# Attention kernel: bias terms of the projections contracted over 128 rows padded with zeros

## The chip, the core and the metric

One Trainium2 chip; the kernel runs on one of its cores. The metric is the device time of the whole program in microseconds (us). The engines are TensorE (PE, with its weight loads PEld), VectorE (DVE), ScalarE (ACT), GpSimd (POOL) and SyncE (SP, which here only issues DMAs). Each runs its own program in order and waits on semaphores.

## What is computed

A cross attention with 16 heads of 16 columns, a residual and a normalisation, then an expert layer. Cut to what matters here:

```python
def reference(x, ctx_1024, Wq, bq, Wk, bk, Wv, bv, gamma, beta, gate_weight, w1, b1, w2, b2):   # x, ctx: (16, 256, 256)
    def attention(encoded, decoded):
        q = decoded @ Wq.T + bq
        k = encoded @ Wk.T + bk
        v = encoded @ Wv.T + bv
        # 16 heads of 16 columns each
        attn = jax.nn.softmax(jnp.einsum('bhqd,bhkd->bhqk', q, k), axis=-1)
        z = jnp.einsum('bhqk,bhkd->bhqd', attn, v).reshape(B, Sq, D)
        return layernorm(z + decoded) * gamma + beta
    x = x + attention(ctx_1024, layernorm(x))
    ...
    return x + experts(layernorm(x))        # 8 experts, hidden 1024, gated by a rank over all logits
```

## The kernel before

The program has two stages, `attention` and `experts`. `attention` goes over the 16 batches of 256 tokens; each engine has a `body(b, live)` that `over_batches` (line 153) runs for every b, unrolled at both ends and a loop between. In body b the heads of batch b are worked off (two halves h of eight heads j) while the projections of batch n = b + 1 and the tail of batch b - 1 and b - 2 are done in between. The order on each engine is written out by hand in its body.

Every product of the projections is made from a high and a low part of each operand (fp32r), so `three` (line 579) issues three matmuls (high by high, high by low, low by high) for each of two chunks of 128 rows, 256 columns wide. To these six it appends the bias as a seventh matmul of the same accumulation. For q and k the bias is `qk_bias`, eight rows (high and low parts of the two biases in their two halves), as weights, and a column of `pick`, which selects two of the eight rows, spread over 256 columns, as the moving operand. For v it is `one`, two rows of ones, as weights and `v_bias`, two rows, moving. `project(n, h)` (line 593) makes one half of q and of k in the PSUM bank `turn`; `values(n)` (line 601) makes v for two blocks of 128 tokens there. So a batch has three such places on PE, each with two bias matmuls: `project(n, 0)` at (h, j) = (0, 4), `values(n)` at (0, 7), `project(n, 1)` at (1, 1). All of these matmuls are recorded at line 583.

Around them, for one head: PE makes scores three heads ahead (`score`, line 608, recorded at 615), DVE takes the negative maximum two heads ahead (`minus_max`, line 497), ACT makes the exponentials (`exp`, line 382), PE turns them (`turn_probs`, line 618, recorded at 623), DVE copies them out of PSUM (`keep_turned`, line 503), and PE multiplies four heads at a time with v (`attend`, line 634). A score waits until the exponential that used its PSUM bank before is done.

For a half of q and k, ACT copies the high part out of `turn` to `qk_hi` (`qk_high`, recorded at line 393), and DVE makes the low part `qk_lo` (line 512). SP then issues five DMAs that stack the heads of the half into `qk_stk[h]` (`stack`, line 208). `qk_high` waits not only for the projection but also, since the DMAs read `qk_hi`, for the five stacking DMAs of the half before (line 392):

```python
wait(act, qk_full, 2 * n + h + 1)
wait(act, stacked[1 - h], 16 * STACK_DMAS * (n + h))
act.activation(qk_hi[:], turn, ACT.Copy).then_inc(qk_hi_ready, 1)
```

`norm_z` (line 514; its last operation is at 522) makes the normalised z of a half of the batch on DVE. SP's body is, in this order: load x of batch b + 2, store z of the second half of batch b - 1 (`store_z`), load it again in the other layout (`load_z`, which waits for the store to land), load the context of batch b + 2, `stack(b + 1, 0)`, `stack(b + 1, 1)`, store and load z of the first half of batch b.

At the start POOL fills constants: `gate_raw`, the two `qk_stk` (128 x 4096 each), `one`, parts of `v`, `stats`, `power`, and then raises `const_set`, for which SP's loads of x and of the context and PE wait. DVE splits the weights and biases and writes `pick`, `v_bias` and `qk_bias`.

Of the kernel before, what the change touches and what calls it, by code (L numbers as in the profile page):

```python
# [11 lines left out]
F32 = mybir.dt.float32  # L12
F32R = mybir.dt.float32r
I32 = mybir.dt.int32
ALU = mybir.AluOpType
# [3 lines left out]
P = 128  # L19
B, S, D = 16, 256, 256  # L20
HEADS = 16
DH = D // HEADS
KC = D // P
# [17 lines left out]
def wait(eng, sem, value):  # L41

    if isinstance(value, int) and value <= 0:
        return
    eng.wait_ge(sem, value)
# [11 lines left out]
def attention(nc, ctx, io, keep):  # L57

    x1, x2T_hi, x2T_lo, logits, ident, psum, stages, raw_loaded = keep

    def sb(name, shape, dt=F32):
        return ctx.enter_context(nc.sbuf_tensor(name, shape, dt))

    def sem(name):
        return ctx.enter_context(nc.semaphore(name))
# [9 lines left out]
    beta = sb("beta", [P, TB, D])  # L75
    b_qk = sb("b_qk", [P, 2, KC])
    b_parts = sb("b_parts", [P, 2, 2, KC], F32R)
    qk_bias = sb("qk_bias", [4 * KC, P], F32R)
    v_bias = sb("v_bias", [2, D], F32R)
    pick = sb("pick", [4 * KC, 2 * KC], F32R)  # L80
    one = sb("one", [2, 1], F32R)
    tiny = sb("tiny", [P, 1])

    ctx_raw = sb("ctx_raw", [P, KC, S])
# [45 lines left out]
    back = psum[:, 7, :].rearrange("p (c q) -> p c q", c=2)  # L130
# [2 lines left out]
    w_loaded, b_loaded, x_loaded, ctx_loaded, t_loaded = (sem(n) for n in ("w_loaded", "b_loaded", "x_loaded", "ctx_loaded", "t_loaded"))  # L133
    stacked = [sem(f"stacked{h}") for h in range(2)]
    z_stored = [sem(f"z_stored{h}") for h in range(2)]
    bias_split, b_parts_set, bias_turned, bias_set, tiny_set = (sem(n) for n in (
        "bias_split", "b_parts_set", "bias_turned", "bias_set", "tiny_set"))
    gate_set, const_set, in_root_done, after_root_done, xb_ready, x1_ready, v_pos_done, v_ready, ctx_hi_done, ctx_ready = (sem(n) for n in (
        "gate_set", "const_set", "in_root_done", "after_root_done", "xb_ready", "x1_ready", "v_pos_done", "v_ready", "ctx_hi_done", "ctx_ready"))
    exp_done, xT_hi_ready, qk_hi_ready, zT_ready, xres_ready, u_ready, xhat2_ready, xhat_ready, x2T_hi_ready, lgT_ready = (sem(n) for n in (  # L140
# [5 lines left out]
    s_full, probsT_full, pv_full, z_full, xT_full, qk_full, v_full, x2T_full, lgT_full, lg_full = (sem(n) for n in (  # L146
        "s_full", "probsT_full", "pv_full", "z_full", "xT_full", "qk_full", "v_full", "x2T_full", "lgT_full", "lg_full"))
# [112 lines left out]
    @block.gpsimd  # L260
    def _(pool):
        pool.memset(gate_raw, 0.0).then_inc(gate_set, 1)
        for h in range(2):
            pool.memset(qk_stk[h][:].bitcast(F32), 0.0)
        pool.memset(one[:].bitcast(F32), 1.0)
# [196 lines left out]
    def _(dve):  # L462
# [14 lines left out]
        v_hi, v_lo, v_low = u[0:2, 1, :], xhat2[0:2, 0, :], xhat2[0:2, 1, :]  # L477
        dve.tensor_copy(split[0], b_qk[:])
        dve.tensor_copy(v_hi.bitcast(F32R), u[0:2, 0, :])
        dve.tensor_tensor(pick[:], ident[0:4 * KC, 0:2 * KC], ident[0:4 * KC, 2 * KC:4 * KC], ALU.add).then_inc(bias_split, 1)  # L480
        dve.wait_ge(tiny_set, 1)
        dve.tensor_scalar(tiny[:], tiny[:], 1e-30, None, ALU.mult).then_inc(tiny_set, 1)
        dve.wait_ge(bias_split, 1)
# [2 lines left out]
        dve.wait_ge(bias_split, 2)  # L486
        dve.tensor_scalar(v_low, v_lo, ident[0:2, 1:2], None, ALU.mult).then_inc(bias_split, 1)
        dve.wait_ge(bias_split, 3)
        dve.scalar_tensor_tensor(v_bias[:], v_hi, ident[0:2, 0:1], v_low, ALU.mult, ALU.add)
        dve.wait_ge(bias_turned, 1)  # L490
        dve.tensor_copy(qk_bias[:], back[0:4 * KC, 0, 0:P]).then_inc(bias_set, 1)
        dve.wait_ge(const_set, 1)

        def minus_max(at):
# [77 lines left out]
    def _(pe):  # L572
# [6 lines left out]
        def three(out, terms, bias_term=()):  # L579

            flat = [(a[i], m[j]) for a, m in terms for i, j in ((0, 0), (0, 1), (1, 0))] + list(bias_term)
            for i, (a, m) in enumerate(flat):
                last = pe.matmul(out, a, m, start=(i == 0), stop=(i == len(flat) - 1))
            return last
# [8 lines left out]
        def project(n, h):  # L593
            wait(pe, ctx_ready, n + 1)
            half = slice(h * P, (h + 1) * P)
            three(turn[:, 0, :], [((w_hi["q"][:, c, half], w_lo["q"][:, c, half]), (xT_hi[:, c, :], xT_lo[:, c, :])) for c in range(KC)],
                  [(qk_bias[:], pick[:, h:h + 1].to_broadcast([4 * KC, S]))])
            three(turn[:, 1, :], [((w_hi["k"][:, c, half], w_lo["k"][:, c, half]), (ctx_hi[:, c, :], ctx_lo[:, c, :])) for c in range(KC)],
                  [(qk_bias[:], pick[:, KC + h:KC + h + 1].to_broadcast([4 * KC, S]))]).then_inc(qk_full, 1)

        def values(n):
            for i in range(TB):
                tok = slice(i * P, (i + 1) * P)
                last = three(turn[:, i, :], [((ctx_hi[:, c, tok], ctx_lo[:, c, tok]), (w_hi["v"][:, c, :], w_lo["v"][:, c, :])) for c in range(KC)],
                             [(one[:].to_broadcast([2, P]), v_bias[:])])
            last.then_inc(v_full, 1)

        def score(b, h, j):
# [37 lines left out]
        def body(b, live):  # L646
            p, p2, p3, n = b - 1, b - 2, b - 3, b + 1
            for h in range(2):
                for j in range(UH):
# [11 lines left out]
                    if (h, j) == (0, 4) and live(1):  # L661
                        wait(pe, xT_lo_ready, n + 1)
                        project(n, 0)
                    if (h, j) == (0, 7) and live(1):
                        wait(pe, qk_lo_ready, 2 * n + 1)
                        values(n)
                    if (h, j) == (1, 1) and live(1):
                        wait(pe, v_raw_ready, n + 1)
                        project(n, 1)
# [417 lines left out]
def build(nc, io):  # L1087
    with ExitStack() as ctx:
        x1 = ctx.enter_context(nc.sbuf_tensor("x1", [P, TILES, D], F32))
        x2T_hi = ctx.enter_context(nc.sbuf_tensor("x2T_hi", [P, KC, TOKENS], F32R))  # L1090
        x2T_lo = ctx.enter_context(nc.sbuf_tensor("x2T_lo", [P, KC, TOKENS], F32R))
        logits = ctx.enter_context(nc.sbuf_tensor("logits", [P, TILES, E], F32))
        ident = ctx.enter_context(nc.sbuf_tensor("ident", [P, P], F32))

        stages = [ctx.enter_context(nc.sbuf_tensor(f"stage{i}", [P, KC * H], F32)) for i in range(2)]
        psum = ctx.enter_context(nc.psum_tensor("psum", [P, 8, 512], F32))
        ident_zero = ctx.enter_context(nc.semaphore("ident_zero"))
        raw_loaded = ctx.enter_context(nc.semaphore("raw_loaded"))
        keep = (x1, x2T_hi, x2T_lo, logits, ident, psum, stages, raw_loaded)
        with nc.Block() as block:  # L1100
            @block.gpsimd
            def _(pool):
                pool.memset(ident[:], 0.0).then_inc(ident_zero, 1)
                pool.wait_ge(ident_zero, 1)
                pool.affine_select(out=ident[:], in_=ident[:], compare_op=ALU.not_equal, fill=1.0, base=0,
                                   pattern=[[-1, P]], channel_multiplier=1)
        with ExitStack() as part:
            attention(nc, part, io, keep)
        with ExitStack() as part:
            experts(nc, part, io, keep)  # L1110
# [46 lines left out]
```

## Time and profile before

| | us |
|---|---|
| median of 3 runs | 2005.53 |
| lowest, highest | 2004.92, 2008.13 |
| the profiled execution | 2002.05 |
| its span, first to last instruction | 2000.3 |
| PE busy (matmuls) in the span | 1897.0 (95%) |
| DVE busy | 1152.6 (58%) |
| ACT busy | 688.5 (34%) |
| POOL busy | 390.3 (20%) |

Times in the trace count from the start of the span. The attention lies before about 495 us, the experts behind 545 us. A row of the view in order of time shows the start, the length, the engine, the line, the operation with output and inputs, how many instructions were merged into it, and in brackets how long the engine was idle before it and what ended that. Matmul ends are modelled, so distances between starts say more than lengths. PEclk is the clock that TensorE was granted, as a share of full speed (1.00 is 2.4 GHz, 0.50 is 1.2 GHz).

### The profile page before, as it was taken

Reading aid. Unit: us, or ns where it says so; the run is one execution under the profiler, and the core shown is the slowest. Engines: PE = TensorE matmul, PEld = TensorE weight load, DVE = VectorE, ACT = ScalarE, POOL = GpSimd, SP = SyncE. Lnnn points to the kernel's source line nnn. Section 1 sums busy time; section 2 is a strip of 40 time slices with the busy share of each in tenths; the row PEclk is TensorE's granted clock in tenths of the full one; section 3 lists DMA queues with packets and bytes.
Section 4 is the critical chain, followed back from the end, with each engine's and each line's share of the span. In section 5 each row is a group of like instructions: output and inputs, shape, how many; then the busy total and the mean of one; then the engine's idle time right before and its main releaser. Section 6 shows DMA issues by size and latency. Waiting matters only on the chain.

```text
span 2000.3 us, 37132 instructions
## 1 busy us (share of the span) xinstructions
PE 1897.0 (95%) x12939; PEld 1662.9 (83%) x12939; DVE 1152.6 (58%) x2280; ACT 688.5 (34%) x1301; POOL 390.3 (20%) x681
## 2 busy tenths in 40 slices
PE   4999999998499999999999999999999999999998
PEld 3776777776288989999999999999999999999997
DVE  4888888888377564444444444454444444444444
ACT  2667766766322222222222222222222222222222
POOL 4354555554300031100110110011011001100000
PEclk9999999999599999999999999999999999999999
DMA  4665656664100110010000001000100100000000
GB/s 86 87 93 85 92 87 98 81 92 62 54 2 0 42 44 1 0 43 1 0 21 22 1 0 42 1 0 0 43 1 0 42 1 0 0 1 12 21 21 32
DMA packets 75833, 65.53 MB, mean 33 GB/s; under 512 B 38138, under 2 KB 66916, under 8 KB 73700
## 3 DMA queue, kind: packets, MB, share of 16 engines
q1 hardware_dynamic: 75748, 64.40, 17.9%
q8 instruction: 53, 0.87, 0.2%
q14 instruction: 32, 0.26, 0.1%
HBM read 30.72 MB, written 8.39 MB: 20 GB/s over the span
## 4 chain that ended last, share of the span: by engine, by line
PE 71%; DVE 1%; ACT 0%; issue 0%; DVEq 0%; ACTq 0%
PE psum L1028 35%; PE psum L1015 35%; DVE stage L971 0%; DVE h_lo L919 0%; ACT h_raw L851 0%; PE psum L1055 0%; DVE h_hi L917 0%; PE psum L1075 0%; DVE x L927 0%; DVE w_lo L891 0%; ACT w_hi L843 0%; PE psum L1065 0%; DVE bit L965 0%; DVE x L993 0%; DVE tried L967 0%
## 5 line engine op out<-in xcount | busy, mean ns | idle before, releaser
L851 ACT ACTIVATE h_raw<-psum,b 128x512 f32<-128x512 f32 x512 | 351.9, 687 | 1085.9 <-PE psum L1015 1085.9
L917 DVE CAST h_hi<-h_raw 128x512 fp32r<-128x512 f32 x512 | 223.1, 436 | 692.1 <-ACT h_raw L851 689.0
L1028 PE MATMUL psum<-w_hi,h_hi 128*128 128x256 f32 x2048 | 575.8, 281 | 1.8 <-DVE h_lo L919 1.8
L1028 PE MATMUL psum<-w_hi,h_lo 128*128 128x256 f32 x2048 | 575.0, 281 | 0.0
L1028 PE MATMUL psum<-w_lo,h_hi 128*128 128x256 f32 x2048 | 574.5, 281 | 0.0
L1015 PE MATMUL psum<-x2T_hi,w_hi 128*128 (+1 forms) x1024 | 409.4, 400 | 4.9 <-DVE w_lo L891 4.9
L1028 PEld LDWEIGHTS psum<-w_lo,h_hi 128*128 128x128 f32 x2048 | 390.7, 191 | 19.0
L1028 PEld LDWEIGHTS psum<-w_hi,h_hi 128*128 128x128 f32 x2048 | 384.5, 188 | 26.1 <-DVE h_lo L919 3.9
L1015 PE MATMUL psum<-x2T_lo,w_hi 128*128 (+1 forms) x1024 | 405.1, 396 | 0.0
L1015 PE MATMUL psum<-x2T_hi,w_lo 128*128 (+1 forms) x1024 | 399.0, 390 | 0.0
L1028 PEld LDWEIGHTS psum<-w_hi,h_lo 128*128 128x128 f32 x2048 | 384.4, 188 | 0.0
L919 DVE TENSOR_TENSOR h_lo<-h_raw,h_hi 128x512 fp32r<-128x512 f32 x512 | 358.5, 700 | 17.7
L828 POOL CAST w_hi<-stage 128x512 fp32r<-128x512 f32 x56 | 46.1, 823 | 1098.7 <-PE psum L1028 936.3
L1015 PEld LDWEIGHTS psum<-x2T_hi,w_lo 128*128 128x128 f32 x1024 | 192.9, 188 | 44.4
L382 ACT ACTIVATE probs<-psum,neg_max 128x256 f32<-128x256 f32 x512 | 212.3, 483 | 37.3 <-DVE neg_max L497 32.4
L1015 PEld LDWEIGHTS psum<-x2T_hi,w_hi 128*128 128x128 f32 x1024 | 192.8, 188 | 29.7 <-DVE w_lo L891 5.3
L1015 PEld LDWEIGHTS psum<-x2T_lo,w_hi 128*128 128x128 f32 x1024 | 194.9, 190 | 21.1
L503 DVE TENSOR_SCALAR stage<-psum 128x512 f32<-128x512 f32 x256 | 175.3, 685 | 61.9 <-PE psum L623 61.7
L623 PE MATMUL psum<-ident,probs 128*128 128x128 f32 x1024 | 164.6, 284 | 14.2 <-ACT probs L382 11.3
L497 DVE TENSOR_REDUCE neg_max<-psum 128x2 f32<-128x512 f32 x256 | 174.0, 680 | 1.2 <-PE psum L615 1.0
L623 PEld LDWEIGHTS psum<-ident,probs 128*128 128x128 f32 x1024 | 112.5, 142 | 57.0 <-ACT probs L382 30.3
L615 PE MATMUL psum<-qk_stk 128*128 128x256 f32 x512 | 125.7, 328 | 18.7 <-ACT probs L382 18.6
(154 smaller groups left out, 1494.4 us busy)
## 6 DMA issues: line engine op xcount, KB each, us to landing
qk_stk<-qk_hi SPq DMA_DIRECT2D x32, 256.0 KB, 4.6
qk_stk<-qk_hi SPq DMA_DIRECT2D x64, 128.0 KB, 5.7
qk_stk<-qk_lo SPq DMA_DIRECT2D x64, 128.0 KB, 6.1
stage<-in_w1T SPq DMA_DIRECT2D x8, 1024.0 KB, 5.0
stage<-in_w2T SPq DMA_DIRECT2D x8, 1024.0 KB, 7.1
x<-in_x SPq DMA_DIRECT2D x16, 256.0 KB, 2.7
ctx_raw<-in_ctxT SPq DMA_DIRECT2D x16, 256.0 KB, 3.5
z_rows<-z SPq DMA_DIRECT2D x32, 128.0 KB, 3.5
```

Of the source, the lines that this page charges most:

```text
L382: last = act.activation(probs[j % PROBS][:, c, :], scores[SCORE_BANK[k]][:, c, :], ACT.Exp, bias=neg_max[:, k, c:c + 1])
L497: dve.tensor_reduce(neg_max[:, k, :], scores[SCORE_BANK[k]], AX_X, ALU.max, negate=True).then_inc(max_done, 1)
L503: dve.tensor_scalar(probsT[j], turned[j % 2], 0.0, None, ALU.max).then_inc(probsT_ready, 1)
L615: last = pe.matmul(scores[SCORE_BANK[k]][:, c, :], qk_stk[h][:, j, 0, c * P:(c + 1) * P], qk_stk[h][:, j, 1, :], start=True, stop=True)
L623: last = pe.transpose(turned[j % 2][:, c, i * P:(i + 1) * P], probs[j % PROBS][:, i, c * P:(c + 1) * P], ident[:])
L828: pool.tensor_copy(hi, raw).then_inc(w_hi_done, 1)
L851: act.activation(h_raw[j % 2][:], h_bank[j % HB], ACT.Gelu_apprx_tanh, bias=b1_now[s][:, j:j + 1]).then_inc(gelu_done, 1)
L917: dve.tensor_copy(h_hi[j % HN][:], h_raw[j % 2][:]).then_inc(h_hi_done, 1)
L919: dve.tensor_tensor(h_lo[j % HN][:], h_raw[j % 2][:], h_hi[j % HN][:].bitcast(F32), ALU.subtract).then_inc(h_split, 1)
L1015: last = pe.matmul(h_bank[j % HB], a, m, start=(i == 0), stop=(i == len(terms) - 1))
L1028: last = pe.matmul(y_bank[y][:, c, :], a[j % HN][:, tok], m[s][:, j, :], start=(j == 0 and i == 0 and c % 2 == 0), stop=(j == JC - 1 and i ...
```

## The change

The operands of the bias matmuls get 128 rows. `qk_bias` and `v_bias` are filled with zeros by two memsets on POOL, which stand behind the memset of `gate_raw` and ahead of those of `qk_stk`; the second one raises `bias_zero`, and DVE waits for that before it writes rows 0 and 1 of `v_bias` and rows 0 to 7 of `qk_bias`. `pick` is made from all 128 rows of the identity (its rows from 8 on are zero), `one` is 128 rows of ones. The 96 bias matmuls (64 for q and k, 32 for v) then contract over 128 rows, at the same 256 columns. Nothing else is changed; the order on every engine is that of before.

```diff
-    qk_bias = sb("qk_bias", [4 * KC, P], F32R)
-    v_bias = sb("v_bias", [2, D], F32R)
-    pick = sb("pick", [4 * KC, 2 * KC], F32R)
-    one = sb("one", [2, 1], F32R)
+    qk_bias = sb("qk_bias", [P, P], F32R)
+    v_bias = sb("v_bias", [P, D], F32R)
+    pick = sb("pick", [P, 2 * KC], F32R)
+    one = sb("one", [P, 1], F32R)
...
         pool.memset(gate_raw, 0.0).then_inc(gate_set, 1)
+        pool.memset(qk_bias[:].bitcast(F32), 0.0)
+        pool.memset(v_bias[:].bitcast(F32), 0.0).then_inc(bias_zero, 1)
         for h in range(2):
             pool.memset(qk_stk[h][:].bitcast(F32), 0.0)
...
-        dve.tensor_tensor(pick[:], ident[0:4 * KC, 0:2 * KC], ident[0:4 * KC, 2 * KC:4 * KC], ALU.add).then_inc(bias_split, 1)
+        dve.tensor_tensor(pick[:], ident[:, 0:2 * KC], ident[:, 2 * KC:4 * KC], ALU.add).then_inc(bias_split, 1)
...
-        dve.scalar_tensor_tensor(v_bias[:], v_hi, ident[0:2, 0:1], v_low, ALU.mult, ALU.add)
+        dve.wait_ge(bias_zero, 1)
+        dve.scalar_tensor_tensor(v_bias[0:2, :], v_hi, ident[0:2, 0:1], v_low, ALU.mult, ALU.add)
         dve.wait_ge(bias_turned, 1)
-        dve.tensor_copy(qk_bias[:], back[0:4 * KC, 0, 0:P]).then_inc(bias_set, 1)
+        dve.tensor_copy(qk_bias[0:4 * KC, :], back[0:4 * KC, 0, 0:P]).then_inc(bias_set, 1)
...
-                  [(qk_bias[:], pick[:, h:h + 1].to_broadcast([4 * KC, S]))])
+                  [(qk_bias[:], pick[:, h:h + 1].to_broadcast([P, S]))])
...
-                  [(qk_bias[:], pick[:, KC + h:KC + h + 1].to_broadcast([4 * KC, S]))]).then_inc(qk_full, 1)
+                  [(qk_bias[:], pick[:, KC + h:KC + h + 1].to_broadcast([P, S]))]).then_inc(qk_full, 1)
...
-                             [(one[:].to_broadcast([2, P]), v_bias[:])])
+                             [(one[:].to_broadcast([P, P]), v_bias[:])])
```

## Rows read from the trace of the kernel before

**Rows 1.** Windows, attention: stretch, length, busy per engine, clock, DMA share, GB/s.
```profile
45.00:495.00 450.00, 412.62 (x3462) 322.75 (x3461) 388.92 (x716) 306.18 (x727) 227.05 (x470) 0.99 0.62 88
```

**Rows 2.** In order of time, PE, `project(n, 0)` of one batch.
```profile
252.85 0.28 PE L583 MATMUL psum<-xT_lo,wq_hi 128*128 128x256 f32 x1
252.97 0.28 PE L583 MATMUL psum<-xT_hi,wq_lo 128*128 128x256 f32 x1
253.18 0.37 PE L583 MATMUL psum<-pick,qk_bias 8*128 8x256 f32 x1
...
253.82 0.28 PE L583 MATMUL psum<-ctx_hi,wk_lo 128*128 128x256 f32 x1
...
254.18 0.28 PE L583 MATMUL psum<-ctx_hi,wk_lo 128*128 128x256 f32 x1
...
254.69 0.66 PE L623 MATMUL psum<-ident,probs 128*128 128x128 f32 x4
```

**Rows 3.** Waits, 60 to 480 us: who for whom, us, times, longest.
```profile
ACT qk_hi L393 <- DMA qk_stk<-qk_hi: 37.2, 14, 3.7
```

**Rows 4.** In order of time, ACT, second `qk_hi` of four batches.
```profile
178.07 0.60 ACT L393 ACTIVATE qk_hi<-psum 128x512 fp32r<-128x512 f32 x1 [2.92 <-DMA qk_stk<-qk_hi]
...
208.71 0.60 ACT L393 ACTIVATE qk_hi<-psum 128x512 fp32r<-128x512 f32 x1 [2.51 <-DMA qk_stk<-qk_hi]
...
267.17 0.60 ACT L393 ACTIVATE qk_hi<-psum 128x512 fp32r<-128x512 f32 x1 [2.56 <-DMA qk_stk<-qk_hi]
...
442.60 0.60 ACT L393 ACTIVATE qk_hi<-psum 128x512 fp32r<-128x512 f32 x1 [2.49 <-DMA qk_stk<-qk_hi]
```

**Rows 5.** In order of time, PE, behind `project(n, 1)` of that batch.
```profile
265.76 0.37 PE L583 MATMUL psum<-pick,qk_bias 8*128 8x256 f32 x1
...
267.48 0.65 PE L643 MATMUL psum<-ident,zT 128*128 128x128 f32 x4
268.55 0.66 PE L623 MATMUL psum<-ident,probs 128*128 128x128 f32 x4 [0.43 <-ACT probs L382]
270.25 0.51 PE L615 MATMUL psum<-qk_stk 128*128 128x256 f32 x2 [1.04 <-ACT probs L382]
...
272.81 0.66 PE L623 MATMUL psum<-ident,probs 128*128 128x128 f32 x4
```

**Rows 6.** In order of time, DVE, the same batch and the one before.
```profile
244.25 0.69 DVE L503 TENSOR_SCALAR stage<-psum 128x512 f32<-128x512 f32 x1 [0.61 <-PE psum L623]
...
253.71 0.42 DVE L522 TENSOR_TENSOR z<-psum,z_inv 128x256 f32<-128x256 f32 x1
...
266.76 0.69 DVE L503 TENSOR_SCALAR stage<-psum 128x512 f32<-128x512 f32 x1 [1.02 <-PE psum L623]
...
273.50 0.69 DVE L503 TENSOR_SCALAR stage<-psum 128x512 f32<-128x512 f32 x1 [0.64 <-PE psum L623]
```

**Rows 7.** In order of time, SP, store of z and first stacking DMA.
```profile
254.39 0.40 SPq L223 DMA_DIRECT2D z_rows<-z  x1
...
258.10 0.58 SPq L213 DMA_DIRECT2D qk_stk<-qk_hi  x1
```

**Rows 8.** In order of time, PE, the same transposes in three other batches.
```profile
92.39 0.66 PE L623 MATMUL psum<-ident,probs 128*128 128x128 f32 x4 [1.60 <-ACT probs L382]
...
121.04 0.66 PE L623 MATMUL psum<-ident,probs 128*128 128x128 f32 x4 [1.16 <-ACT probs L382]
...
179.45 0.66 PE L623 MATMUL psum<-ident,probs 128*128 128x128 f32 x4 [0.79 <-ACT probs L382]
```

**Rows 9.** Windows behind two of these waits; the clock is the third from last.
```profile
182.05:185.46 3.41, 3.41 (x25) 1.81 (x24) 1.53 (x3) 2.94 (x8) 1.27 (x1) 0.50 0.80 119
...
93.30:96.70 3.40, 3.40 (x24) 2.05 (x23) 2.85 (x6) 3.17 (x8) 1.63 (x2) 0.50 0.52 91
```

**Rows 10.** In order of time, POOL and DVE, the start.
```profile
1.78 0.31 POOL L262 MEMSET stage<- 128x256 f32 x1 [0.29 <-POOLq L1100]
...
6.15 3.12 DVE L468 CAST wq_hi<-stage 128x512 fp32r<-128x512 f32 x1 [6.15 <-DMA stage<-in_gateT]
```

More of the change, by code:

```diff
@@ L135, in attention @@
     z_stored = [sem(f"z_stored{h}") for h in range(2)]
-    bias_split, b_parts_set, bias_turned, bias_set, tiny_set = (sem(n) for n in (
-        "bias_split", "b_parts_set", "bias_turned", "bias_set", "tiny_set"))
+    bias_zero, bias_split, b_parts_set, bias_turned, bias_set, tiny_set = (sem(n) for n in (
+        "bias_zero", "bias_split", "b_parts_set", "bias_turned", "bias_set", "tiny_set"))
     gate_set, const_set, in_root_done, after_root_done, xb_ready, x1_ready, v_pos_done, v_ready, ctx_hi_done, ctx_ready = (sem(n) for n in (
```

## The prediction

> **What bounds the kernel now.** I read the windows by stage first. The change touches only the attention, 45 to 495 us of the span, 15 batches in steady state; there TensorE (PE) is busy 413 of 450 us, at a mean clock of 0.99 [rows 1]. That looks like a stage bound by PE. The view of waits speaks against it: ScalarE (ACT), at line 393 (`qk_hi`), waits 37.2 us in 14 waits, one per batch, for the DMAs that stack the heads [rows 3]. So I followed one batch round.
>
> The second `qk_hi` of a batch starts at 267.17, 208.71, 178.07 or 442.60 us, each when the DMA lands [rows 4]. The eight periods from 208.71 to 442.60 average 29.24 us. From such a start the chain is this. ACT does exp, a normalisation and exp again; PE waits for the first exp at 268.55 and for the second at 270.25 [rows 5]. From 270.25 PE works through to the transposes at 272.81 [rows 5], which VectorE (DVE) awaits and gets at 273.50 [rows 6]: 6.33 us after the `qk_hi`. From there DVE works without a gap until it makes z: in the batch before, from its wait that ends at 244.25 to line 522 at 253.71, 9.46 us [rows 6]. Then z is stored at 254.39, reloaded, the next context is loaded, and the first of five stacking DMAs goes out at 258.10 [rows 7]; the last one lands when ACT starts at 267.17: 13.46 us after line 522. The three parts sum to 29.25 us, which is the period. This ring (DMA, ACT, a short piece of PE, DVE, DMA) sets the time of a batch, and **no bias matmul lies on it**. They all lie beside it, between 252 and 266.1 us, while the DMA part of the ring runs. The last one starts at 265.76 and takes 0.37 [rows 5], so it is done about 1 us before ACT starts.
>
> **The change part by part.**
>
> *The 96 bias matmuls.* Matmuls of 128 rows follow each other at 0.12 us (252.85 to 252.97) [rows 2]. The one of 8 rows starts 0.21 after its neighbour; from that neighbour at 252.97 to the third full matmul behind the bias, at 253.82, it is 0.85 us, where four steps of 0.12 would be 0.48: 0.37 saved. At the end of a projection it is 254.18 to 254.69, 0.51 for two steps, 0.27 saved [rows 2]. So 0.64 us per projection, three of them (q and k twice, v once) in a batch: 1.9 us of PE per batch, 29 us over 15 batches. The bounds are 0 (rows don't matter, the distance has another cause) and these 1.9; I take 1.9, because the full matmuls in the same accumulation stand next to it with the same 256 columns.
>
> The Trainium skill, in "TensorE: Matmul & The Clock Gate", section "LDWEIGHTS (loading the stationary operand)", says that the time of a weight load goes with its columns and not with its rows, so 32 rows cost what 128 do. Taken for the whole matmul, that rule makes this term 0 and the forecast the time of before; the distances in rows 2 speak against it.
>
> *What the 1.9 us is worth.* DVE has gaps in this stretch for it to shrink, the last of 1.02 us at 266.76 [rows 6], so PE gets ahead and finishes the second q and k projection 1.9 us earlier, and DVE nearly as much. Then both stand before the DMA landing, which has not moved: its issue at 258.10 follows the store and reload of z, and needs of PE only what was finished well before. So the exp at 268.55 and everything behind it starts when it did. The gain on the path is 0 in these batches.
>
> *What is late next.* The 1.9 us becomes PE idle time in one place. After the z transposes at 267.48 PE now waits 0.43 us for the exp, works 0.66, and waits another 1.04 [rows 5]. Behind the change the first wait is 0.43 + 1.9 = 2.3, with the second 3.4. This place is delicate. In the batch whose first wait was 0.79 us (before 179.45) [rows 8] the granted clock was at its lower level, 0.50 of full or 1.2 GHz, from 182.05 to 185.46 [rows 9], right in the piece of PE work that belongs to the ring. That batch took 208.71 - 178.07 = 30.64 us [rows 4], 1.40 more than 29.24. Another, with a first wait of 1.60 (before 92.39) [rows 8], was at the lower level from 93.30 on [rows 9]. A third, with 1.16 (before 121.04) [rows 8], kept its clock, and so did those with 0.43 or near it: two drops of that length in 450 us give just the 0.99 of rows 1. So two of the three batches with a first wait of 0.8 to 1.6 us dropped, and after the change nearly all have over 2.
>
> The Trainium skill says in the same page, section "HAM oscillation — how this bites in real kernels", that an engine which waits between bursts of matmuls goes back to the lower clock again and again, in every turn of the loop. By that rule all 12 batches that have no drop yet would get one, 12 x 1.40 = 16.8 us, where I count 10; the two drops of rows 9 agree with it, the wait of 1.16 in rows 8 doesn't.
>
> I take 10 further drops of 12 at 1.40 = **+14.0 us**. One drop costs between 0 (it falls into the wait itself) and 2.56, the whole ring piece 270.25 to 272.81 once more [rows 5]; I take 1.40, the only one measured from period to period.
>
> *The start.* Two memsets more on GpSimd (POOL): one of 128x256 takes 0.31 us [rows 10], both under 0.6. DVE's first cast takes 3.12 us while POOL fills its tiles [rows 10], so up to 0.6 us of it may be on the path; the SP loads behind `const_set` have slack. DVE's new wait for `bias_zero` is for a memset ahead of the 7 us of `qk_stk` and is free; `pick` on 128 rows keeps its columns. Against that the very first projection runs at the lower clock (as all of PE does there), where 0.64 is about 1.3 us (an estimate, twice), and its stacking DMA starts that much earlier, as nothing else holds it yet. Net -0.7, and at the other end, after batch 14, where ACT waits for PE and not for a DMA, some -0.3: **-1 us** together.
>
> *Sum.* +14.0 - 1.0 = +13.0 on the profiled execution's 2002.05 us, 2015.0. That execution is 3.5 us below the median of 2005.53, so I forecast **2018.5**. The experts, which follow, are unchanged.
>
> **The rivals.**
>
> *Hidden, and the clock holds (no change).* PE saves its 1.9 us per batch, waits them out, and the clock stays up, or the matmuls get no shorter at all (the change doesn't do what it says). For it: the batch with 1.16 us that kept its clock [rows 8]. Against it: waits of 0.79 and 1.60, shorter than those to come, brought two drops. Time: 2005.5 - 1 = 2004.5.
>
> *Faster, the ring gives way.* If a landing follows PE more than I think (a queue that starts earlier, DVE ahead through the whole batch), part of the 1.9 us comes through. All of it in 15 batches would be 29 us, 1976; a third, 1995. For it: PE's 413 of 450 busy, and the first `qk_hi` and the v copy of each batch that do wait for PE. Against: the ring closes at 29.25 without a bias matmul, in all 14 batches.
>
> *Slower, from the clock* is the forecast itself; it decides at the drops per batch: 3 or fewer of 12 would be within the measurement. A harder form, where the lower level lasts through a second stretch, costs 12 x 2.56 = 31 us: 2035.
>
> **How the numbers follow.** The forecast has 0.63, its own range 2009 (a few cheap drops) to 2031. Hidden has 0.23, faster 0.12, the harder form 0.02. A range of 2002 to 2031 takes in the forecast and the hidden case and leaves out the faster case and the harder form, 0.14, and a little more for sizes. A measurement of this kernel can tell about 0.2%, 4 us, from no change: faster 0.12, same 0.24 (hidden, and a forecast with hardly any drops), slower 0.64.
>
> **What would show it.** In the changed profile: full matmuls and bias matmuls at the same 0.12 us; the second `qk_hi` still waiting for the DMA in 14 batches, now over 4 us instead of 2.56 [rows 4]; PE waiting over 2 us for the exp behind the z transposes; a granted clock of 0.50 after that wait in most batches, with periods near 30.5 us, and 29.2 where it holds. The forecast is wrong if the periods go below 29 (the ring was not what I say) or stay at 29.2 with the clock at 1.00 (the longer wait does no harm).

## The result and the profile after

The changed kernel takes 2017.79 us (median of 6 runs, 2015.58 to 2019.24), the kernel before 2005.22 (median of 6, 2002.76 to 2008.13): a ratio of 1.0061 with a 95% interval from 1.0049 to 1.0074. It is slower, 12.6 us by the medians, where 2018.5 was forecast with a range of 2002 to 2031. The profiled execution of the changed kernel has a span of 2016.0 us, 15.7 more than that of before; that execution of before took 2002.05 us, 3 us less than its median, so what follows explains 15.7 us and not 12.6.

| us | before | after |
|---|---|---|
| median | 2005.22 | 2017.79 |
| span of the profiled execution | 2000.3 | 2016.0 |
| PE busy | 1897.0 | 1878.4 |
| mean granted clock | 0.987 | 0.973 |

So PE has 19 us less to do and the program takes 16 us more. Lines have moved by two or three: 393 is now 395 (`qk_hi`), 503 is 506, 522 is 525, 583 is 586, 615 is 618, 623 is 626, 643 is 646.

The projection, in order of time, PE, the end of `project(n, 1)` of one batch and what follows it (it answers to rows 2 and 5):

```profile
268.87 0.28 PE L586 MATMUL psum<-xT_hi,wq_lo 128*128 128x256 f32 x1
268.99 0.27 PE L586 MATMUL psum<-pick,qk_bias 128*128 128x256 f32 x1
269.10 0.28 PE L586 MATMUL psum<-ctx_hi,wk_hi 128*128 128x256 f32 x1
...
269.69 0.28 PE L586 MATMUL psum<-ctx_hi,wk_lo 128*128 128x256 f32 x1
269.81 0.27 PE L586 MATMUL psum<-pick,qk_bias 128*128 128x256 f32 x1
269.92 0.60 PE L626 MATMUL psum<-ident,probs 128*128 128x128 f32 x4
...
271.27 0.65 PE L646 MATMUL psum<-ident,zT 128*128 128x128 f32 x4
274.38 0.66 PE L626 MATMUL psum<-ident,probs 128*128 128x128 f32 x4 [2.46 <-ACT probs L384]
276.08 0.51 PE L618 MATMUL psum<-qk_stk 128*128 128x256 f32 x2 [1.04 <-ACT probs L384]
...
277.10 1.04 PE L593 MATMUL psum<-ident,xhat 128*128 128x128 f32 x4
278.07 1.94 PE L637 MATMUL psum<-stage,v 128*32 128x256 f32 x16
279.94 0.92 PE L626 MATMUL psum<-ident,probs 128*128 128x128 f32 x4
```

The bias matmuls now start 0.12 us behind their neighbour (268.87, 268.99, 269.10), where it was 0.21 and 0.30. The time won turns up behind the z transposes (271.27) as a wait: 2.46 us for the exp, where it was 0.43. And the four transposes at 277.10, which took 0.53 from start to start in the kernel before, take 0.97, the sixteen matmuls behind them 1.87: PE works at half the clock. The windows of the changed kernel (stretch, length, busy time of PE, PEld, DVE, ACT, POOL, clock, DMA share, GB/s):

```profile
45.00:495.00 450.00, 384.02 (x3326) 315.63 (x3325) 374.71 (x684) 293.62 (x698) 219.14 (x457) 0.94 0.61 85
...
277.11:280.52 3.41, 3.41 (x25) 1.81 (x24) 1.40 (x3) 2.81 (x7) 0.12 (x1) 0.50 0.84 125
304.42:311.25 6.83, 5.60 (x32) 3.84 (x32) 4.45 (x8) 6.19 (x15) 2.93 (x4) 0.50 0.38 57
```

The mean clock of the attention falls from 0.99 [rows 1] to 0.94, which is about 0.06 x 450 / 0.5 = 54 us at 0.50, where before had two stretches of 3.4. By the clock in the trace it dropped in 12 of the 14 batches, 10 more than before: seven times for 3.41 us and five times for 6.83. The second `qk_hi` of a batch, in order of time, ACT (it answers to rows 4):

```profile
61.21 0.60 ACT L395 ACTIVATE qk_hi<-psum 128x512 fp32r<-128x512 f32 x1 [2.82 <-DMA qk_stk<-qk_hi]
...
242.46 0.60 ACT L395 ACTIVATE qk_hi<-psum 128x512 fp32r<-128x512 f32 x1 [3.98 <-DMA qk_stk<-qk_hi]
...
273.00 0.60 ACT L395 ACTIVATE qk_hi<-psum 128x512 fp32r<-128x512 f32 x1 [3.87 <-DMA qk_stk<-qk_hi]
...
303.69 0.60 ACT L395 ACTIVATE qk_hi<-psum 128x512 fp32r<-128x512 f32 x1 [3.99 <-DMA qk_stk<-qk_hi]
...
335.19 0.60 ACT L395 ACTIVATE qk_hi<-psum 128x512 fp32r<-128x512 f32 x1 [4.28 <-DMA qk_stk<-qk_hi]
...
457.83 0.60 ACT L395 ACTIVATE qk_hi<-psum 128x512 fp32r<-128x512 f32 x1 [3.81 <-DMA qk_stk<-qk_hi]
...
487.50 0.60 ACT L395 ACTIVATE qk_hi<-psum 128x512 fp32r<-128x512 f32 x1 [2.94 <-DMA qk_stk<-qk_hi]
```

It still waits for the stacking DMAs, in all 14 batches that did before and now in a fifteenth (487.50). The seven periods from 242.46 to 457.83 average 30.77 us, where before had 29.24. Where the ring grew is seen on DVE, in order of time (it answers to rows 6):

```profile
250.33 0.69 DVE L506 TENSOR_SCALAR stage<-psum 128x512 f32<-128x512 f32 x1 [2.37 <-PE psum L626]
259.69 0.42 DVE L525 TENSOR_TENSOR z<-psum,z_inv 128x256 f32<-128x256 f32 x1
...
270.55 0.69 DVE L506 TENSOR_SCALAR stage<-psum 128x512 f32<-128x512 f32 x1 [0.29 <-PE psum L626]
```

From `qk_hi` at 242.46 to DVE's wait that ends at 250.33 it is 7.87 us (6.33 before), from there to line 525 at 259.69 9.36 (9.46 before), from there to the next `qk_hi` at 273.00 13.31 (13.46 before). The DVE and DMA parts of the ring are what they were; the piece with PE in it, and that alone, has grown by 1.54.

### The profile page after: what moved, and what is told of

Same layout as the page of the kernel before. It is cut to its first block, busy times and chain, and to the rows that moved or that the text cites. A ratio compares the mean times of both kernels' runs of the same rounds, so it can differ in the third digit from the quotient of the medians.

```text
span 2016.0 us, 37135 instructions
## 1 busy us (share of the span) xinstructions
PE 1878.4 (93%) x12939; PEld 1664.8 (83%) x12939; DVE 1154.8 (57%) x2280; ACT 687.7 (34%) x1301; POOL 390.5 (19%) x683
## 4 chain that ended last, share of the span: by engine, by line
PE 71%; DVE 1%; ACT 0%; issue 0%; DVEq 0%; ACTq 0%
PE psum L1031 35%; PE psum L1018 35%; DVE stage L974 0%; DVE h_lo L922 0%; ACT h_raw L854 0%; PE psum L1058 0%; DVE h_hi L920 0%; PE psum L1078 0%; DVE x L930 0%; DVE w_lo L894 0%; ACT w_hi L846 0%; PE psum L1068 0%; DVE bit L968 0%; DVE x L996 0%; DVE tried L970 0%
## 5 line engine op out<-in xcount | busy, mean ns | idle before, releaser
L626 PE MATMUL psum<-ident,probs 128*128 128x128 f32 x1024 | 169.2, 290 | 47.5 <-ACT probs L384 45.9
L626 PEld LDWEIGHTS psum<-ident,probs 128*128 128x128 f32 x1024 | 118.9, 146 | 87.2 <-ACT probs L384 70.3
L618 PE MATMUL psum<-qk_stk 128*128 128x256 f32 x512 | 130.0, 338 | 19.5 <-ACT probs L384 14.7
```

The lines of the kernel that those rows point to most:

```text
L618: last = pe.matmul(scores[SCORE_BANK[k]][:, c, :], qk_stk[h][:, j, 0, c * P:(c + 1) * P], qk_stk[h][:, j, 1, :], start=True, stop=True)
L626: last = pe.transpose(turned[j % 2][:, c, i * P:(i + 1) * P], probs[j % PROBS][:, i, c * P:(c + 1) * P], ident[:])
```

## The experiments

The theory to test: the padding does make PE faster; the stacking DMAs set the period and hide that; what is left of it is a longer wait of PE, in which the clock falls, and the fall costs on the ring. The rivals: the padded rows lower the clock themselves, or some other part (the start, the waits of other engines, contention) makes the loss.

**Filling the wait.** The changed kernel, with work put into PE's wait whose result is overwritten:

```diff
+    FILL = 17
...
+        def fill(b):
+            wait(pe, probsT_ready, head(b, 1, 4) - 1)
+            for i in range(FILL):
+                pe.matmul(turned[0][:, 0, :], w_hi["q"][:, 0, 0:P], w_hi["k"][:, 0, :], start=True, stop=True)
...
+                    if live(0) and (h, j) == (1, 4):
+                        fill(b)
                     if live(0):
                         turn_probs(b, h, j)
```

> The changed kernel with 17 more matmuls of 128 rows by 256 columns per batch on PE (34.. us of work over the program: 17 x 0.12 = 2.0 us per batch), put into its wait between the z transposes and the transposes that wait for the exp; their result is overwritten. Theory A (the longer wait of PE lets the clock fall, the stacking DMAs set the period): the wait is filled, the clock stays at 1.00 in the attention, the period returns from 30.7 to 29.2 us and the time to about 2004, though PE has more to do. Theory B (the padded rows themselves pull the clock down or cost time): nothing returns, 2018 or, with 2 us more per batch, up to 2045. Theory C (the loss is at the start or outside the batches): 2018.

It took 2009.85 us (profiled 2002.43), 1.0011 times before with an interval from 0.9997 to 1.0024: not distinguishable from the time of before, with 272 matmuls more, though 2004 was expected. The windows of the profiled execution, three batches in a row:

```profile
208.00:237.00 29.00, 26.51 (x244) 22.25 (x243) 25.60 (x47) 19.92 (x48) 15.65 (x33) 1.00 0.64 90
237.00:266.00 29.00, 26.30 (x243) 22.05 (x242) 25.58 (x47) 20.13 (x48) 14.55 (x30) 1.00 0.64 90
266.50:297.00 30.50, 27.74 (x242) 23.07 (x242) 25.59 (x47) 20.33 (x49) 16.08 (x35) 0.94 0.60 86
```

Its second `qk_hi` in order of time, ACT, round the same three:

```profile
207.79 0.60 ACT L396 ACTIVATE qk_hi<-psum 128x512 fp32r<-128x512 f32 x1 [3.92 <-DMA qk_stk<-qk_hi]
...
237.16 0.60 ACT L396 ACTIVATE qk_hi<-psum 128x512 fp32r<-128x512 f32 x1 [4.13 <-DMA qk_stk<-qk_hi]
...
266.49 0.60 ACT L396 ACTIVATE qk_hi<-psum 128x512 fp32r<-128x512 f32 x1 [4.10 <-DMA qk_stk<-qk_hi]
...
296.89 0.60 ACT L396 ACTIVATE qk_hi<-psum 128x512 fp32r<-128x512 f32 x1 [3.67 <-DMA qk_stk<-qk_hi]
```

Two batches with the clock at 1.00 take 29.37 and 29.33 us, the one with a drop 30.40. Five batches still drop here, so the fill was a little short. This execution is one of the two fastest of ten; those at the median have a mean clock of 0.982 where it has 0.987, so presumably they have a few drops more. What follows is that the period goes with the clock, at the same padded matmuls.

**Less work, no padding.** The kernel before without the bias matmuls, so that no bias is added to q, k and v:

```diff
-                  [(qk_bias[:], pick[:, h:h + 1].to_broadcast([4 * KC, S]))])
+                  [])
...
-                  [(qk_bias[:], pick[:, KC + h:KC + h + 1].to_broadcast([4 * KC, S]))]).then_inc(qk_full, 1)
+                  []).then_inc(qk_full, 1)
...
-                             [(one[:].to_broadcast([2, P]), v_bias[:])])
+                             [])
```

> The kernel before with the 96 bias matmuls left out (the biases of q, k and v are not added). By the rows of before PE saves 0.49 + 0.39 = 0.88 us per projection, 2.6 per batch, more than the 1.9 of the change, and no padded row exists. Theory A: PE's wait behind the z transposes grows to about 3 us, the clock falls to 0.50 in most batches, periods near 30.7, about 2018, slower than before with less work. Theory B (padded rows are the cause): the clock holds, 2004 or faster.

2014.09 us, 1.0028 times before, from 1.0015 to 1.0041: slower, though 96 matmuls are gone and no padded row exists. The clock of the profiled execution is 0.977. PE in order of time, the transposes that wait for the exp in one batch:

```profile
243.10 0.66 PE L623 MATMUL psum<-ident,probs 128*128 128x128 f32 x4 [3.39 <-ACT probs L382]
```

and ACT, the second `qk_hi` of that batch and of the seventh behind it:

```profile
241.72 0.60 ACT L393 ACTIVATE qk_hi<-psum 128x512 fp32r<-128x512 f32 x1 [4.57 <-DMA qk_stk<-qk_hi]
...
456.36 0.60 ACT L393 ACTIVATE qk_hi<-psum 128x512 fp32r<-128x512 f32 x1 [4.33 <-DMA qk_stk<-qk_hi]
```

PE waits 3.39 us for the exp, and the seven periods average (456.36 - 241.72) / 7 = 30.66. That is the changed kernel's behaviour without its padding, so the clock falls without any padded row.

**Opening the ring.** Two buffers each for `qk_hi` and `qk_lo`, in the changed kernel and in the one before; to make room, both keep `gamma` and `beta` once and not twice:

```diff
-    qk_hi, qk_lo = (sb(n, [P, 2, S], F32R) for n in ("qk_hi", "qk_lo"))
+    qk_hi, qk_lo = ([sb(f"{n}{h}", [P, 2, S], F32R) for h in range(2)] for n in ("qk_hi", "qk_lo"))
...
-            wait(act, stacked[1 - h], 16 * STACK_DMAS * (n + h))
-            act.activation(qk_hi[:], turn, ACT.Copy).then_inc(qk_hi_ready, 1)
+            wait(act, stacked[h], 16 * STACK_DMAS * n)
+            act.activation(qk_hi[h][:], turn, ACT.Copy).then_inc(qk_hi_ready, 1)
```

> The changed kernel with two buffers each for qk_hi and qk_lo, one per half, so that the copy of the second half no longer waits for the stacking DMAs of the first (gamma and beta are kept once instead of twice to make room). Theory A: line 395 waits for PE only, the ring of DMA, ACT, PE and DVE is open, PE's 1.9 us per batch reach the path: a period between 25.9 (all of PE's work) and 28, no long wait and a clock of 1.00, 1970 to 1988. If the stacking DMAs were not what sets the period, it stays at 30.7 and the time at 2018.

> The kernel before with the same two buffers. Theory A: the second copy of q and k waits for PE's bias matmul, which ends about 1 us before the landing: the period falls by 0.5 to 1 us, to 28.3, the time to 1990 to 1998; then the padded rows are worth 0.5 to 1.9 us per batch beside this kernel, 7 to 28 us in all, where they cost 13 with one buffer. If padding is worth nothing on PE, both kernels with two buffers are alike.

With the padding 1957.25 us, 0.975 times before (0.9733 to 0.9766); without it 1987.94, 0.9901 (0.9885 to 0.9918). The padded one was 13 us faster than expected, although its period (26.23 us, below) lies in the expected 25.9 to 28, so the time given with that period was too high; the other was 2 us faster than expected. The padded one is faster than both kernels of this case. Its second `qk_hi`, ACT in order of time:

```profile
266.99 0.60 ACT L395 ACTIVATE qk_hi<-psum 128x512 fp32r<-128x512 f32 x1 [0.98 <-PE psum L586]
...
398.14 0.60 ACT L395 ACTIVATE qk_hi<-psum 128x512 fp32r<-128x512 f32 x1 [0.98 <-PE psum L586]
```

and that of the kernel with 8 and 2 rows:

```profile
258.40 0.60 ACT L393 ACTIVATE qk_hi<-psum 128x512 fp32r<-128x512 f32 x1 [1.56 <-PE psum L583]
...
400.41 0.60 ACT L393 ACTIVATE qk_hi<-psum 128x512 fp32r<-128x512 f32 x1 [1.56 <-PE psum L583]
```

Both now wait for PE and not for a DMA; the five periods are 26.23 and 28.40 us. The 0.84 us from 29.24 to 28.40 fits the lead that the bias matmuls had on the landing, about 1 us by rows 5. The further 2.17 is what the padding is worth per batch where it counts. The clock is 1.00 from 45 to 445 us in both.

**Filling both waits, with and without the padding.** The fill as above with 22 matmuls in the first wait and 8 behind the transposes, ahead of the score that waits 1.04 us; in the kernel before `FILL` is 3, 8:

```diff
+    FILL = 22, 8
...
+        def fill(b, k):
+            wait(pe, probsT_ready, head(b, 1, 4) - 1 + k)
+            for i in range(FILL[k]):
+                pe.matmul(turned[k][:, 0, :], w_hi["q"][:, 0, 0:P], w_hi["k"][:, 0, :], start=True, stop=True)
```

> The changed kernel with 22 extra matmuls in PE's first wait and 8 in the second one behind it (30 per batch, 3.5 us of PE work that is overwritten). Theory A (only the lower clock costs; 17 extra matmuls left 5 drops and a period of 29.3 where the clock held): hardly any drop in the attention, periods of 29.2 throughout, so 14 x 29.2 = 409 us from the first to the last second-half copy of q and k, where the changed kernel has 426 and before has 408; with the earlier start of the changed kernel (1.4 us) and its shorter end (0.9) 2000 to 2004. Theory D (part of the loss is not the clock but PE being late or contention in the ring): over 2006.

> The kernel before with 3 extra matmuls of 128 rows in the first wait and 8 in the second (11 per batch, 1.3 us of PE work that is overwritten). With the clock held in this kernel as in e7_fill_both, what is left between the two is what the padded rows are worth outside the ring of the batches. Theory A: the two drops of before go (2 x 1.4 us) and perhaps the one at its end (1 to 2 us): 1999 to 2003, and e7_fill_both at 1997.5 is 1.5 to 5 us below it, from the first projections at the lower clock and the end. If the extra matmuls only cost time here: 2005 to 2010.

With the padding 1997.52 us, 0.9962 times before (0.9948 to 0.9975); without it 1997.92, 0.9959 (0.9945 to 0.9972). Both came out below what was expected, and alike, where the padded one was expected 1.5 to 5 us below the other. The window of the padded one:

```profile
45.00:445.00 400.00, 382.65 (x3490) 327.86 (x3488) 347.97 (x636) 270.19 (x646) 205.83 (x429) 1.00 0.64 90
```

PE is busier than in any other run, 383 of 400 us, and the clock stays at 1.00. PE in order of time, one batch, shows the two waits filled:

```profile
262.31 0.65 PE L652 MATMUL psum<-ident,zT 128*128 128x128 f32 x4
262.71 2.87 PE L625 MATMUL psum<-wk_hi,wq_hi 128*128 128x256 f32 x22
265.80 0.66 PE L632 MATMUL psum<-ident,probs 128*128 128x128 f32 x4 [0.22 <-ACT probs L385]
266.21 1.20 PE L625 MATMUL psum<-wk_hi,wq_hi 128*128 128x256 f32 x8
267.50 0.51 PE L619 MATMUL psum<-qk_stk 128*128 128x256 f32 x2
```

The first and the last second-half `qk_hi` of the steady batches, ACT in order of time, in the padded kernel with both waits filled,

```profile
61.10 0.60 ACT L396 ACTIVATE qk_hi<-psum 128x512 fp32r<-128x512 f32 x1 [2.82 <-DMA qk_stk<-qk_hi]
...
469.00 0.60 ACT L396 ACTIVATE qk_hi<-psum 128x512 fp32r<-128x512 f32 x1 [3.29 <-DMA qk_stk<-qk_hi]
```

in the kernel before with both filled,

```profile
63.15 0.60 ACT L394 ACTIVATE qk_hi<-psum 128x512 fp32r<-128x512 f32 x1 [2.23 <-DMA qk_stk<-qk_hi]
...
471.52 0.60 ACT L394 ACTIVATE qk_hi<-psum 128x512 fp32r<-128x512 f32 x1 [1.65 <-DMA qk_stk<-qk_hi]
```

and in the kernel before as it was:

```profile
62.60 0.60 ACT L393 ACTIVATE qk_hi<-psum 128x512 fp32r<-128x512 f32 x1 [2.28 <-DMA qk_stk<-qk_hi]
...
470.86 0.60 ACT L393 ACTIVATE qk_hi<-psum 128x512 fp32r<-128x512 f32 x1 [1.56 <-PE psum L583]
```

From the first to the last it is 407.90 us with padding and both waits filled, 408.37 without padding and both filled, 408.26 in the kernel before, and 426.29 in the changed kernel (487.50 - 61.21). So the whole loss in the batches, 18 us, goes with the clock, and with the clock held the padding is worth nothing within the measurement.

**One part alone.** Only v padded, in the kernel before:

```diff
-    v_bias = sb("v_bias", [2, D], F32R)
-    one = sb("one", [2, 1], F32R)
+    v_bias = sb("v_bias", [P, D], F32R)
+    one = sb("one", [P, 1], F32R)
...
+        pool.memset(v_bias[:].bitcast(F32), 0.0).then_inc(bias_zero, 1)
...
-                             [(one[:].to_broadcast([2, P]), v_bias[:])])
+                             [(one[:].to_broadcast([P, P]), v_bias[:])])
```

And only q and k, in the changed kernel:

```diff
-    v_bias = sb("v_bias", [P, D], F32R)
-    one = sb("one", [P, 1], F32R)
+    v_bias = sb("v_bias", [2, D], F32R)
+    one = sb("one", [2, 1], F32R)
...
-                             [(one[:].to_broadcast([P, P]), v_bias[:])])
+                             [(one[:].to_broadcast([2, P]), v_bias[:])])
```

> Only the v bias padded to 128 rows; q and k stay at 8. PE saves 0.64 us per batch, so its wait grows from 0.43 to about 1.1 us. Theory A: waits of 0.8 to 1.6 us dropped the clock in two batches of three before, so some 5 to 8 drops at 1.4, 2005 + 4 to 9: 2009 to 2014. If the loss went with the padded rows or with the work saved in proportion: a third of 12.6, 2009.

> Only the q and k biases padded; v stays at 2 rows. PE saves 1.3 us per batch, its wait grows from 0.43 to 1.7 us. Theory A: drops in nearly every batch, as with the whole change, since the wait is already over 1.6: 10 to 12 of 14, 2014 to 2019. In proportion to the work saved: two thirds of 12.6, 2013.

v alone: 2019.24 us, 1.0064 times before (1.0043 to 1.0085). q and k alone: 2015.47, 1.0047 (1.0031 to 1.0063). The first expectation missed: a third of the saving costs as much as all of it, and the trace has 11 drops where 5 to 8 were expected. PE in order of time, v alone, one batch:

```profile
248.29 0.66 PE L625 MATMUL psum<-ident,probs 128*128 128x128 f32 x4 [1.87 <-ACT probs L383]
```

The first wait is 1.87 us here, not the 1.1 that the saving alone makes; the stacking DMAs landed later in this batch than in those of rows 4, and why was not followed. From 121 us on the first waits of this kernel lie between 0.96 and 1.97 us, and their length does not decide: the clock fell in the batches with waits of 0.96 (before 431.68) and 1.21 (before 401.32) and held in those with 1.13 (before 309.51) and 1.37 (before 280.28). What decides there stays open. The loss is a step and not a proportion. For q and k alone the time is as expected, with 9 drops where 10 to 12 were expected, five of them of 6.83 us. The windows show both kinds of batch side by side, the first with a drop and a period of 31.92 us (304.65 to 336.57), the second without one and 29.41 (to 365.98):

```profile
304.60:336.50 31.90, 27.91 (x226) 22.51 (x226) 25.60 (x47) 20.38 (x48) 15.58 (x33) 0.89 0.58 82
336.50:366.00 29.50, 25.37 (x226) 20.59 (x226) 25.59 (x47) 20.29 (x49) 15.75 (x33) 1.00 0.63 89
```

## Why the prediction was right, and where it was off

*The ring.* Right. Its DVE and DMA parts measure 9.36 and 13.31 us after the change, and taking the DMA out of it brought 2.5% with the padding.

*The 96 matmuls.* The direction was right and the size low: 1.9 us per batch were forecast, the two kernels with two buffers differ by 2.17. The term left out the step behind the transposes that follow a projection (to the score behind them 0.41 us before, 0.35 after). The distances around the bias matmuls went with the rows, while their weight loads took 181 ns at 8 rows and 189 at 128 (medians). With these loads the Trainium skill's rule of "TensorE: Matmul & The Clock Gate", section "LDWEIGHTS (loading the stationary operand)", agrees, that the time of a load goes with its columns and not with its rows. The Trainium skill also says, in "TensorEngine Tiling (Array Packing)", section "Key Properties", that a change of the tiling mode, not just of the tile, drains TensorE. The gaps of 0.21 and 0.30 us that vanish with equal rows would agree with it if a matmul of 8 rows is such a change; no run here shows that, nor the drain by itself, so why few rows cost time stays open.

*Hidden behind the DMA.* Right: 1997.52 against 1997.92 with the clock held. That DVE and ACT would get ahead nearly as much as PE was too much: in the batch shown DVE's last gap shrank from 1.02 to 0.29 us, and ACT's wait for the DMA grew by 1.3 us (2.56 to 3.87). Between 60 and 480 us it grew from 37.2 to 56.6 us in 14 waits, 1.4 us each, and it is over 4 us in six of them, not in all.

*The wait.* Right: 2.3 us forecast, 2.46 measured in the batch shown, 2.40 to 2.87 in the ten batches from 177 us on.

*The drops.* Their number was right, 10 more; it was a choice between 8, two thirds of 12, and all 12. One batch with a wait of 2.32 us kept its clock (from 149.90 to 179.32 us, a period of 29.42), and so did the first one (from 61.21), with 1.61. The rule of the Trainium skill in "TensorE: Matmul & The Clock Gate", section "HAM oscillation — how this bites in real kernels", that an engine which waits between bursts of matmuls goes back to the lower clock in every turn of the loop, agrees in 12 batches and not in these two; the waits that it describes are longer than the 2.46 us here. The price of a drop was the mis-sized term: 1.40 us, taken from one drop. The 14 periods grew by 426.29 - 408.26 = 18.0 us, 1.8 per drop. A lower clock of 3.41 us costs 1.45 (30.69, from 273.00 to 303.69, less 29.24), which is the forecast price; but five of the twelve last 6.83, and one of these costs 2.26 (31.50, from 303.69 to 335.19). Nor was 1.40 the only price on record: the other drop of the kernel before (from 93.30) lies in a period of 28.65 us between periods of 28.41 and 28.82, where next to no cost is seen. That the lower clock could last longer was held for a rival with a chance of 0.02, and it is a part of the result.

*The start and the end.* -1.0 us was forecast. The first of the steady `qk_hi` comes 1.39 us earlier (62.60 to 61.21) and the rest behind the last one is 0.9 shorter (2000.3 - 470.86 = 1529.4 against 1528.5): -2.3. Where the 0.9 comes from was not followed; the forecast's reason for it, that ACT waits for PE behind batch 14, no longer holds, as it waits for the DMA there (487.50). So +14.0 - 1.0 was +18.0 - 2.3 by the profiled executions, 13.0 against 15.7, and the misses partly cancelled. That 2018.5 lies within 1 us of 2017.79 is in part luck too: the medians are 12.6 apart and not 15.7, as the profiled execution of before was 3 us below its median.

## What to carry to other kernels

Before a saving on an engine is counted, follow one turn of the loop from an event to the same event of the next turn until the parts add up to the period, and see whether the saving lies on that ring; a copy that waits for the DMA that reads its buffer is easily overlooked in a stage where PE is 90% busy. A saving beside the ring is not neutral on PE: here it turned into a wait, and behind most such waits the clock was lower for work that is on the ring. Then either open the ring (here two buffers, 2.5% with the change that had cost 0.6% without them) or keep the wait filled.

## What was not expected of the hardware

The kernel before gained 0.4% from 11 matmuls per batch whose result is overwritten (2005.07 to 1997.92 us). In the profiled executions this is not won in the batches, which take 408.37 us with the fill and 408.26 without: the period with the drop at 182 us fell from 30.64 to 29.52, but most others grew a little. The 4 us between the two spans are won behind the last second-half `qk_hi` (1996.3 - 471.52 = 1524.8 us against 1529.4), where a drop of the kernel before, from 499.5 to 502.9 us, is gone; the rest of it was not followed. The lower clock came in stretches of 3.41 and of 6.83 us, and in the two batches above the longer one cost 2.3 us where the shorter cost 1.45. And the cost does not grow with the wait: beside the 408.26 us of before the 14 periods grew by 18.9 us with v alone (490.51 - 63.34 = 427.17), by 17.3 with q and k alone (487.38 - 61.78 = 425.60), by 18.0 with the whole change, and by 16.7 with the bias matmuls left out (485.96 - 60.98 = 424.98), although the waits of the last are the longest, 3.39 us in the batch shown.
